# The causal mask of the score maxima: VectorE's maximum instruction in place of TensorE products, in a new order of all steps

**Profiler page.** The page is one execution under the profiler, slowest core; times in us unless marked ns, Lnnn a source line. Parts: engine busy times, 40 slices in busy tenths (PEclk is TensorE's granted clock), DMA queues, the critical chain, the costliest instruction groups (busy, mean ns, idle before and its releaser), DMA issues.

```text
span 181.2 us, 3513 instructions; the slowest of 8 cores (177.4 to 181.2 us)
## 1 busy us (share of the span) xinstructions
PE 164.6 (91%) x1287; PEld 120.2 (66%) x1287; DVE 125.3 (69%) x254; ACT 95.2 (53%) x210; POOL 75.5 (42%) x78
## 2 busy tenths in 40 slices
PE   6654999999999999999899999989999999986692
PEld 2132888878867678767587667656677666875471
DVE  6389648987887555656598879876967854338853
ACT  2065655464443544326565747966979578532210
POOL 8553874735499402003645205182247022302420
PEclk9965589888899999999999999999999999999999
DMA  5999940655996179003866599998989620000003
GB/s 104 290 292 358 288 175 4 179 157 127 139 274 187 46 163 250 8 0 95 179 207 205 135 242 268 291 309 199 291 190 204 179 74 17 0 4 0 0 0 116
DMA packets 16944, 28.29 MB, mean 156 GB/s; under 512 B 1440, under 2 KB 8736, under 8 KB 16928
## 3 DMA queue, kind: packets, MB, share of 16 engines
q1 hardware_dynamic: 16928, 28.08, 58.4%
HBM read 18.90 MB, written 9.18 MB: 155 GB/s over the span
## 4 chain that ended last, share of the span: by engine, by line
PE 76%; DMA 9%; DVE 7%; ACT 2%; issue 2%; POOL 1%; SPq 1%; DVEq 0%; POOLq 0%
PE ps L991 33%; PE ps L1069 11%; PE ps L1043 11%; PE ps L1102 9%; DMA at_hl<-out_parts 6%; PE ps L1132 3%; DMA v_all<-x 3%; PE ps L1000 2%; PE ps L1077 2%; PE ps L1046 2%; DVE small L776 1%; DVE rec L863 1%; ACT v_all L645 1%; POOL small L566 1%; DVE xT L791 1%
## 5 line engine op out<-in xcount | busy, mean ns | idle before, releaser
L702 ACT ACTIVATE probs<-ps 128x384 f32<-128x384 f32 (+3 forms) x88 | 42.6, 524 | 29.0 <-PE ps L1077 16.8
L833 DVE TENSOR_REDUCE max_parts<-ps 128x1 f32<-128x512 f32 x64 | 35.8, 584 | 10.4 <-PE ps L1043 7.0
L991 PE MATMUL ps<-xT,w_hl 128*128 128x512 f32 (+1 forms) x144 | 35.7, 384 | 0.1
L1043 PE MATMUL ps<-k_high,q_diag 128*128 128x512 f32 (+2 forms) x96 | 34.7, 396 | 0.8 <-DVE max_parts L833 0.7
L1069 PE MATMUL ps<-query_stack,key_stack 128*128 128x512 f32 (+7 forms) x128 | 34.4, 355 | 0.5 <-ACT probs L702 0.5
L991 PEld LDWEIGHTS ps<-xT,w_hl 128*128 128x128 f32 x144 | 25.7, 204 | 3.8 <-issue 0.2
L991 PE MATMUL ps<-w_hl,xT 128*128 128x512 f32 x96 | 26.9, 411 | 0.0
L1069 PEld LDWEIGHTS ps<-query_stack,key_stack 128*128 128x128 f32 x128 | 22.3, 195 | 2.1 <-issue 0.9
L580 POOL TENSOR_TENSOR rot<-rot,tables 128x512 f32<-128x512 f32 (+1 forms) x9 | 12.8, 1426 | 24.1 <-DVE swapped L800 24.1
L831 DVE TENSOR_REDUCE neg_max<-ps 128x1 f32<-128x128 f32 (+3 forms) x32 | 14.9, 484 | 11.3 <-PE ps L1046 11.2
L1043 PEld LDWEIGHTS ps<-k_high,q_diag 128*128 128x128 f32 x96 | 18.3, 195 | 5.7 <-DVE max_parts L833 2.8
(11 more groups left out here) (102 smaller groups left out, 229.8 us busy)
## 6 DMA issues: line engine op xcount, KB each, us to landing
key_stack<-k_parts SPq DMA_DIRECT2D x8, 768.0 KB, 7.6
k_parts<-k_high SPq DMA_DIRECT2D x16, 256.0 KB, 4.6
v_all<-x SPq DMA_DIRECT2D x4, 512.0 KB, 8.0
k_parts<-low SPq DMA_DIRECT2D x8, 256.0 KB, 4.3
query_stack<-q_parts SPq DMA_DIRECT2D x16, 96.0 KB, 4.1
probs<-wv SPq DMA_DIRECT2D x1, 1024.0 KB, 12.3
q_parts<-q_high SPq DMA_DIRECT2D x8, 128.0 KB, 2.3
raw_end<-wo SPq DMA_DIRECT2D x1, 1024.0 KB, 7.4
```

The source lines that it names most:

```text
L702: nc.scalar.activation(probs_of[b % 2][:, probs_at(u):probs_at(u) + cols], score_bank(g, u)[:, 0:cols], ACT.Exp, scale=SCALE).then_inc(exp ...
L833: nc.vector.tensor_reduce(max_parts[:, i - NB // 2, a:a + 1], src, AX.X, ALU.max).then_inc(max_read, 1)
L991: done = mm(out_ap, stationary(a), moving(b), start=first and p == 0, stop=last_of_group and p == 2)
L1043: last = mm(bank, q_diag[:, g % 2, i].rearrange("p h q -> p (h q)"), k_high[:, g // 2 % 2, a * CHUNK:a * CHUNK + n], start=True, stop=not ...
```

**Old kernel.**

- median of three runs: 184.94 us
- the profiled execution's own time: 182.97 us
- span of its slowest core (cores 177.4 to 181.2 us): 181.2 us
- TensorE matmul busy: 164.6 us, 91%, 1287 instructions
- VectorE busy: 125.3 us, 69%, 254 instructions
- ScalarE busy: 95.2 us, 53%
- GpSimd busy: 75.5 us, 42%
- chain that ended last: TensorE 76%, DMA 9%, VectorE 7%, ScalarE 2%
- maximum products, in that chain: 11%; the mask products 2%

**Task.**

```python
x = x + attention(layernorm(x), wq, wk, wv, wo)
x = x + ffn(layernorm(x), W_base, b_base, W_router, A_stack, B_stack)

# attention: x is (2, 1024, 512), H = 32 heads of HD = 16, all float32
q, k = rotary(x @ wq), rotary(x @ wk)
scores = einsum('bqhd,bkhd->bhqk', q, k) / sqrt(16)
scores = where(causal, scores, finfo.min)
out = einsum('bhqk,bkhd->bqhd', softmax(scores), x @ wv) @ wo
# ffn: base linear layer plus a rank-16 update of the top 2 of 8 experts
out = x @ W_base.T + b_base + lora(x) * (32 / 16)
```

**Change tried.** The mask products on TensorE go, with the identity they used. The bf16 mask becomes 512 wide (384 zeros, then the 128 columns of before), and the piece with the diagonal is reduced by `tensor_tensor_reduce`, which adds a slice of the mask as wide as the piece, writes the sum back to the bank and keeps the maximum. All 96 piece maxima now lie in `max_parts`, set to -3e38 once, and one reduction over 16 columns per row ends a group. The wait for the constants moves from the maximum products to the first score product. `PLAN` is listed anew from beginning to end; its first lines are shown.

```diff
 PLAN = """
-    stats 0; stats 1; rstd 0; norm_even 0; rstd 1; T 0; norm_odd 0; T 1; W K 0; T_high 0; norm_even 1; T_high 1; T_low 0; stats 2;
-    T_low 1; norm_odd 1; T 2; W_low K 0; rstd 2; norm_odd 2; stats 3; norm_even 2; W Q 0; T_high 2; rstd 3; W_low Q 0; T_low 2;
-    T 3; T_high 3; T_low 3; T 4; norm_even 3; T_high 4; W V 0; T 5; K 0 0 0; K 0 0 1; T 6; K 0 0 2; K 0 0 3; W_low V 0; W V 1;
...
+    stats 0; stats 1; rstd 0; norm_even 0; rstd 1; T 0; norm_odd 0; T 1; T_high 0; T_high 1; W K 0; norm_even 1; T_low 0;
+    norm_odd 1; stats 2; T 2; rstd 2; W_low K 0; T_low 1; stats 3; T_high 2; W Q 0; rstd 3; W_low Q 0; T_low 2; T 3; T_high 3;
+    norm_even 2; T_low 3; norm_odd 2; T 4; K 0 0 0; T_high 4; W V 0; W V 1; norm_even 3; K 0 0 1; K 0 0 2; T 5; T 6; W_low V 0;
...
-        ident_b = sb("ident_b", [P, P], BF16)
-        mask_q = sb("mask_q", [P, P], BF16)
+        mask_q = sb("mask_q", [P, CHUNK], BF16)
...
-        max_parts = sb("max_parts", [P, NB // 2, 2])
+        max_parts = sb("max_parts", [P, NB, 2])
...
                 src = ps[:, MAX_BANK[k % 2], 0:key_parts(i)[a]]
-                if len(key_parts(i)) == 1:
-                    nc.vector.tensor_reduce(neg_max[:, g, i:i + 1], src, AX.X, ALU.max, negate=True).then_inc(max_read, 1)
+                if a == len(key_parts(i)) - 1:
+                    hidden = mask_q[:, CHUNK - key_parts(i)[a]:CHUNK]
+                    nc.vector.tensor_tensor_reduce(src, src, hidden, 1.0, LOWEST, op0=ALU.add, op1=ALU.max,
+                                                   accum_out=max_parts[:, i, a:a + 1]).then_inc(max_read, 1)
                 else:
-                    nc.vector.tensor_reduce(max_parts[:, i - NB // 2, a:a + 1], src, AX.X, ALU.max).then_inc(max_read, 1)
+                    nc.vector.tensor_reduce(max_parts[:, i, a:a + 1], src, AX.X, ALU.max).then_inc(max_read, 1)
                 if (i, a) == (NB - 1, 1):
                     dve.wait_ge(max_read, piece_turn[g, i, 1] + 1)
-                    nc.vector.tensor_reduce(neg_max[:, g, NB // 2:NB], max_parts[:], AX.X, ALU.max, negate=True).then_inc(max_ready, 1)
+                    nc.vector.tensor_reduce(neg_max[:, g], max_parts[:], AX.X, ALU.max, negate=True).then_inc(max_ready, 1)
...
                 elif step[0] == "masks":
-                    dve.wait_ge(ident_loaded, 16)
                     dve.wait_ge(rest_of_consts, 16)
-                    nc.vector.tensor_copy(ident_b[:], ident)
-                    nc.vector.tensor_copy(mask_q[:], cst[:, C_MQ:C_MQ + P])
+                    nc.vector.memset(mask_q[:, 0:CHUNK - P], 0.0)
+                    nc.vector.memset(max_parts[:], LOWEST)
+                    nc.vector.tensor_copy(mask_q[:, CHUNK - P:CHUNK], cst[:, C_MQ:C_MQ + P])
...
+                    dve.wait_ge(consts_ready, 1)
...
-                    pe.wait_ge(consts_ready, 1)
                 k, n = piece_turn[g, i, a], key_parts(i)[a]
                 if k >= 2:
 
                     pe.wait_ge(max_read, k - 1)
                 bank = ps[:, MAX_BANK[k % 2], 0:n]
-                diagonal = a == len(key_parts(i)) - 1
-                last = mm(bank, q_diag[:, g % 2, i].rearrange("p h q -> p (h q)"), k_high[:, g // 2 % 2, a * CHUNK:a * CHUNK + n],
-                          start=True, stop=not diagonal)
-                if diagonal:
-                    last = mm(bank[:, n - P:n], ident_b[:], mask_q[:], start=False, stop=True)
-                last.then_inc(max_filled, 1)
+                mm(bank, q_diag[:, g % 2, i].rearrange("p h q -> p (h q)"), k_high[:, g // 2 % 2, a * CHUNK:a * CHUNK + n],
+                   start=True, stop=True).then_inc(max_filled, 1)
...
                 s, n = g % STACKS, score_turn[g, u]
+                if n == 0:
+                    pe.wait_ge(consts_ready, 1)
```

More of the change, by code:

```diff
@@ L55 @@
 MASKED = -1e30
+LOWEST = -3e38
 BATCHES = ((0, 1), (2, 3), (4, 5), (6, 7))
@@ L113 @@
 PLAN = """
-    stats 0; stats 1; rstd 0; norm_even 0; rstd 1; T 0; norm_odd 0; T 1; W K 0; T_high 0; norm_even 1; T_high 1; T_low 0; stats 2;
-    T_low 1; norm_odd 1; T 2; W_low K 0; rstd 2; norm_odd 2; stats 3; norm_even 2; W Q 0; T_high 2; rstd 3; W_low Q 0; T_low 2;
-    T 3; T_high 3; T_low 3; T 4; norm_even 3; T_high 4; W V 0; T 5; K 0 0 0; K 0 0 1; T 6; K 0 0 2; K 0 0 3; W_low V 0; W V 1;
-    T_high 5; T_high 6; W V 2; W V 3; W_low V 1; T_low 4; norm_odd 3; T_low 5; W_low V 2; T 7; V 0 0; read K 0 0; T_high 7; V 0 1;
@@ L118 @@
[L118 to L165, removed]
@@ L166 @@
-    WT_low 4; WT_low 5; S 5 4; S 5 5; M 7 4 0; M 7 4 1; reduce 7 4 0; reduce 7 4 1; PV 5 0; M 7 5 0; S 5 6; S 5 7; M 7 5 1; S 5 8;
-    M 7 6 0; S 5 9; M 7 6 1; S 5 10; WT 6; exp 5 4; exp 5 5; WT 7; exp 5 6; exp 5 7; exp 5 8; exp 5 9; reduce 7 5 0; reduce 7 5 1;
-    reduce 7 6 0; round 6; reduce 7 6 1; M 7 7 0; PV 5 1; PV 5 2; M 7 7 1; S 6 0; reduce 7 7 0; reduce 7 7 1; S 6 1; exp 5 10;
-    S 6 2; PV 5 3; rows 7; round 7; invert 1 0; invert 1 1; divide 1 0 2; S 6 3; S 6 4; exp 6 0; exp 6 1; exp 6 2; O 5 0 2;
@@ L170 @@
-    keep 5; gather 2; S 6 5; WO 0 0 2; S 6 6; S 6 7; invert 2 0; exp 6 3; exp 6 4; exp 6 5; exp 6 6; WT 8; exp 6 7;
-    att_high 1 0 2; WT_low 6; WT_low 7; att_low 1 0 2; S 7 0; S 7 1; PV 6 0; PV 6 1; S 7 2; S 7 3; S 7 4; WO 1 0 2; S 7 5;
-    invert 2 1; divide 2 0 2; exp 7 0; exp 7 1; O 6 0 1; exp 7 2; WT 9; exp 7 3; exp 7 4; S 7 6; S 7 7; exp 7 5; exp 7 6; exp 7 7;
-    att_high 2 0 2; WT_low 8; att_low 2 0 2; WT_low 9; PV 7 0; PV 7 1; S 6 8; S 6 9; S 6 10; O 7 0 1; exp 6 8; exp 6 9; exp 6 10;
@@ L174 @@
-    SEL 3 0 1; S 7 8; PV 6 2; PV 6 3; invert 3 0; divide 3 0 1; WO 2 0 2; S 7 9; S 7 10; exp 7 8; att_high 3 0 1; exp 7 9;
-    exp 7 10; O 6 1 2; att_low 3 0 1; WO 3 0 1; PV 7 2; x1 0; PV 7 3; stats3 0; rstd3 0; O 7 1 2; SEL 3 1 2; xn 0; XT 0;
-    invert 3 1; divide 3 1 2; XT_high 0; att_high 3 1 2; att_low 3 1 2; XT_low 0; WO 3 1 2; x1 1; route 0; top_two 0; stats3 1;
-    xn 1; weigh 0; mix 0; BASE 0 0; BASE 0 1; XT 1; BASE 0 2; BASE 0 3; HT 0; rstd3 1; XT_high 1; HT_high 0; XT_low 1; route 1;
@@ L178 @@
-    HT_low 0; top_two 1; weigh 1; mix 1; BASE 1 0; B 0; BASE 1 1; BASE 1 2; HT 1; BASE 1 3; HT_high 1; HT_low 1; y 0; B 1; y 1
+    stats 0; stats 1; rstd 0; norm_even 0; rstd 1; T 0; norm_odd 0; T 1; T_high 0; T_high 1; W K 0; norm_even 1; T_low 0;
+    norm_odd 1; stats 2; T 2; rstd 2; W_low K 0; T_low 1; stats 3; T_high 2; W Q 0; rstd 3; W_low Q 0; T_low 2; T 3; T_high 3;
+    norm_even 2; T_low 3; norm_odd 2; T 4; K 0 0 0; T_high 4; W V 0; W V 1; norm_even 3; K 0 0 1; K 0 0 2; T 5; T 6; W_low V 0;
@@ new lines @@
+    W V 2; T_high 5; T_high 6; W V 3; W_low V 1; norm_odd 3; T_low 4; T_low 5; W_low V 2; V 0 0; K 0 0 3; T 7; read K 0 0;
+    T_high 7; V 0 1; T_low 6; swap K 0 0; T_low 7; V 0 2; W_low V 3; V 0 3; Q 0 0 0; copy_V 0; W K 1; sine K 0 0; cosine K 0 0;
+    W_low K 1; Q 0 0 1; Q 0 0 2; Q 0 0 3; K 0 1 0; K 0 1 1; add K 0 0; read Q 0 0; high K 0 0; low K 0 0; swap Q 0 0;
+    cosine Q 0 0; sine Q 0 0; K 0 1 2; K 0 1 3; V 1 0; V 1 1; add Q 0 0; W Q 1; read K 0 1; high Q 0 0; swap K 0 1; diagonal 0 0;
@@ new lines @@
+    cosine K 0 1; sine K 0 1; V 1 2; K 1 0 0; V 1 3; K 1 0 1; K 1 0 2; W_low Q 1; low Q 0 0; add K 0 1; masks; diagonal 0 1;
+    diagonal 0 2; diagonal 0 3; copy_V 1; W K 2; high K 0 1; low K 0 1; K 1 0 3; M 0 0 0; M 0 1 0; K 1 1 0; K 1 1 1; K 1 1 2;
+    M 0 2 0; M 0 3 0; read K 1 0; reduce 0 0 0; reduce 0 1 0; swap K 1 0; sine K 1 0; reduce 0 2 0; reduce 0 3 0; cosine K 1 0;
+    add K 1 0; Q 1 0 0; K 1 1 3; M 0 4 0; Q 1 0 1; Q 1 0 2; M 0 4 1; V 2 0; M 0 5 0; M 0 5 1; V 2 1; M 0 6 0; V 2 2; M 0 6 1;
@@ new lines @@
+    Q 1 0 3; V 2 3; read K 1 1; high K 1 0; diagonal 1 0; read Q 1 0; diagonal 1 1; diagonal 1 2; W Q 2; copy_V 2; diagonal 1 3;
+    reduce 0 4 0; reduce 0 4 1; swap K 1 1; reduce 0 5 0; low K 1 0; load 0; cosine K 1 1; reduce 0 5 1; reduce 0 6 0; sine K 1 1;
+    add K 1 1; swap Q 1 0; sine Q 1 0; reduce 0 6 1; V 3 0; M 0 7 0; V 3 1; V 3 2; M 0 7 1; cosine Q 1 0; reduce 0 7 0; add Q 1 0;
+    reduce 0 7 1; M 1 0 0; V 3 3; high K 1 1; high Q 1 0; copy_V 3; diagonal 2 0; W K 3; diagonal 2 1; W Q 3; diagonal 2 2;
@@ new lines @@
+    diagonal 2 3; M 1 1 0; rows 0; M 1 2 0; M 1 3 0; V 4 0; V 4 1; M 1 4 0; reduce 1 0 0; reduce 1 1 0; reduce 1 2 0;
+    reduce 1 3 0; round 0; reduce 1 4 0; M 1 4 1; V 4 2; V 4 3; M 1 5 0; M 1 5 1; V 5 0; V 5 1; M 1 6 0; M 1 6 1; S 0 0; S 0 1;
+    V 5 2; M 1 7 0; ones 0; W_low K 2; W_low Q 2; W_low K 3; low K 1 1; W_low Q 3; reduce 1 4 1; reduce 1 5 0; reduce 1 5 1;
+    reduce 1 6 0; reduce 1 6 1; reduce 1 7 0; M 1 7 1; S 0 2; V 5 3; M 2 0 0; exp 0 0; reduce 1 7 1; S 0 3; S 0 4; rows 1;
+    M 2 1 0; reduce 2 0 0; reduce 2 1 0; round 1; copy_V 4; exp 0 1; copy_V 5; exp 0 2; exp 0 3; Q 2 0 0; Q 2 0 1; M 2 2 0; S 0 5;
@@ new lines @@
+    PV 0 0; Q 2 0 2; M 2 3 0; Q 2 0 3; V 6 0; V 6 1; V 6 2; S 0 6; M 2 4 0; V 6 3; S 0 7; M 2 4 1; V 7 0; M 2 5 0; K 2 0 0;
```

(45 more changed lines are left out.)

**Predicted.** The prediction took TensorE to set the pace: about 6 us of mask products removed, of which about 4 us reach the end, so 184.9 less 4 is 180.9 us, range 177.2 to 184.8.

**After the run.** The edit saved 3.0% of the run time.

The changed kernel takes 178.64 us (median of five runs, 177.69 to 179.74) against 185.46 us (184.80 to 186.32) for the kernel before on the same chip. The ratio is 0.9695, 95% interval 0.9606 to 0.9783, which is about 5.6 us.

The account below looks back on a forecast made before the run.

Parts of the forecast that it names:

- TensorE sets the pace: Between 90 and 150 us TensorE's matmuls are busy 29.44 and 29.59 of each 30 us, VectorE only 24.45 and 21.51.
- The sum for the mask products: On TensorE, 64 removed mask products at about 0.13 us, 0.06 to 0.1 in narrow pieces: about 6 us.
- VectorE's price: Adding the mask in VectorE's reductions costs perhaps 0.05 us for each of 64, 3 us in all.
- TensorE will wait more often: Not all 6 us will show: TensorE waits more for maxima, exponentials and loads; about 4 us reach the end.
- The start and the end: The start and the tail after 150 us hold no mask products; no gain was counted there.
- the predicted 4 us: Of about 6 us of TensorE time saved, about 4 us reach the end of the kernel.
- The strongest way to the other side: VectorE's combined instruction 0.3 us slower each, 19 us in all, TensorE waits: about 189 us; slower by over 1% 0.12.

**Why the prediction was right in its time, and where its steps were not.**

The prediction was 180.9 us, within 177.2 to 184.8, with faster by over 1% the likeliest. Measured were 178.64 us and a ratio of 0.9695. The main cause is the one it named: TensorE sets the pace, and 64 of its products are gone. With the mask moved to VectorE and every step left in the old order, the ratio to the kernel before was 0.9694 (0.9604 to 0.9784), the same as for the whole change within intervals of 0.9% to either side; with the new order alone it was 0.9963 (0.9918 to 1.0009), an interval that includes no difference.

- **The sum for the mask products held; only part of each shows at the next start.** The prediction took 0.13 us for a 512-wide piece, from 0.36 us with the mask to the next product's start less the 0.23 us between projection products of the same width, 0.06 to 0.1 us for narrower ones, and 6 us for all 64. These two distances end at different products. With the products left out and nothing in their place, a 512-wide maximum product took 0.31 us until a score product started, against 0.36 with its mask, and 0.23 until a projection product started, against 0.27 (medians of the eight cores). Like for like the mask thus shows only about 0.05 us at the next start; the rest shows one start later. In the same kernel the second start behind a maximum product came 0.13 us earlier for pieces of 512, 384 and 256 and 0.07 us earlier for those of 128, medians over places where TensorE waits in neither kernel. So the 0.13 us came out, but not by the step that gave it, which is luck; for 384 and 256 the price was set too low. In that kernel the stretch from the first maximum product to the last product with wo (the output weights) shrank by 3.8 us (125.85 to 122.05, medians over the cores), while TensorE's waits for exponentials and maxima grew by 1.7 us, from 0.65 to 2.4 us a core by the same median. So all 64 cost about 5.5 us, an estimate from these two differences that leaves the clock out.

- **VectorE's price was small, as said.** The prediction had 3 us on an engine with a fifth of its time free. With the old order kept, VectorE of the slowest core was busy 125.4 us without any mask and 128.2 us with it, 2.8 us more. The way it comes about was not foreseen: 18 ns more for the 512-wide pass, and a separate 140 ns read of the accumulator that overlaps its neighbours. The Trainium skill, page "VectorE: DVE Perf Modes", section "Two Vector instructions with no wait between them", says that an operation that also writes its accumulator out is two instructions; the trace agrees, with 64 reads of 140 ns. Little of it reached the end: in the old order the median span over the cores was 176.1 us with the mask on VectorE and 175.3 us with no mask at all. The times were the other way round, 179.05 to 179.62 us against 180.51 and 180.62, but there the slowest core without a mask had the lower mean granted clock, 0.94 against 0.95.

- **"TensorE will wait more often" was right, and it has a place.** The prediction let 2 of its 6 us go to waits without saying at which step. By the medians the stretch from the first maximum product to the last product with wo lost 3.75 us of the about 5.5 us that the products cost, and most of what is missing lies in one gap near 107 us. ScalarE's cast of the output weights stands ahead of three exponentials and waits for the weights' DMA, and TensorE waits 1.0 to 2.1 us on every core for the exponentials. On four of the eight cores the granted clock then falls from 1.00 to 0.50, 2.4 to 1.2 GHz, for a stretch around 111 us. In the kernel before, the same cast waited 0.7 and 1.1 us on two of the eight cores and under 0.2 us on the others. With the cast moved behind the three exponentials, no core lost the clock there, and the stretch named above shrank from 122.1 to 120.4 us. That is 5.45 us less than before, close to the price of the products. The ratio to the kernel before went to 0.9563 (0.9439 to 0.9687), an interval that overlaps that of the change itself. The Trainium skill, page "PSUM — Partial Sum Buffer", section "Engine vs sequencer instructions", says that ScalarE's queue is strictly first in, first out; the trace agrees, with 1.87 us in which the cast waits and the exponentials listed behind it start only after it.

- **The start and the end were left out of the sum.** The prediction gave them nothing, since they hold no mask products. By medians over the cores the first maximum product started 1.15 us earlier and the part behind the last product with wo was 0.3 us shorter. The 0.3 us come with the new order: all three kernels that have it show 15.15 or 15.2 us there, the other three 15.5. The 1.15 us stay open, since kernels with the same order up to there differ by up to 0.95 us in that start (36.7, 36.8 and 37.65 with the new one). One part may be the wait for the constants, which the change moves away from the first maximum product: TensorE waited 0.2 to 0.5 us for them on three of eight cores before. These two terms, 1.45 us together, are most of the distance between the predicted 4 us and the measured 5.6; the middle alone lost 3.75 us, so the 4 us came out there.

- **The strongest way to the other side did not come.** It needed some 0.3 us more for each combined instruction. It took 18 ns more for the pass and 140 ns, overlapped, for the read.

**What to carry to other kernels.**

Where one engine is busy all the time, a small instruction taken from it is worth the time by which it delays those behind it. Price it by starts, with and without it, at the same step, and over more than one start: here the next start showed 0.05 us of the price and the one after it 0.13. Putting its work into an instruction that another engine runs anyway was nearly free here, where that engine kept up. Then look at what the faster engine now reaches too early: a copy that waits for a DMA, ahead of work that is urgent, holds everything behind it on its engine.

**What the runs showed of the hardware.**

A short wait costs more than its length when the clock falls behind it. The busy times by stretch on the slowest core of the changed kernel (stretch and its length; busy us of matmuls, weight loads, VectorE, ScalarE and GpSimd; granted clock, DMA share, GB/s):

```profile
108.00:110.00 2.00, 0.51 (x4) 0.27 (x2) 1.14 (x4) 1.45 (x4) 0.76 (x1) 0.99 1.07 246
110.00:112.00 2.00, 2.00 (x23) 1.55 (x22) 0.38 (x1) 1.69 (x5) 1.75 (x2) 0.50 1.05 341
112.00:114.00 2.00, 2.00 (x22) 0.90 (x20) 1.82 (x4) 1.82 (x5) 0.00 (x0) 0.66 1.07 383
```

TensorE was busy 0.51 of 2 us, and in the next 2 us its granted clock was 0.50. Sixteen products with V of one shape, from TensorE's timeline, at the halved clock and at the full one:

```profile
110.24 0.55 PE L1103 MATMUL ps<-probs,v_all 128*32 128x64 f32 x16
...
118.92 0.38 PE L1103 MATMUL ps<-probs,v_all 128*32 128x64 f32 x16
```

They took 0.55 us and 0.38 us. The other four cores had waits of 1.0 to 1.5 us at the same place and kept the clock at 1.00, while one of those that lost it had waited 1.4 us; what tells them apart was not tried. Other kernels show the same spread: with the mask on VectorE and the old order, the clock fell to 0.50 on a core that had waited 1.1 us, and with no mask at all it stayed at 1.00 behind a wait of 1.6 us.

VectorE's combined add-and-maximum shows in the trace as two instructions, a pass that takes 704 ns for 512 columns and a read of 140 ns that starts before the pass ends (in the changed kernel a pass runs from 120.58 us for 0.73 us, and its read starts at 121.22).
